# A two-layer attention kernel: the row of maxima made by VectorE's block transposition, and four waits and loads placed elsewhere

## The edit

The row of maxima: the matmul with the identity (R, `max_row`) and the identity itself go. VectorE transposes the 128 x 32 copy of the maxima in blocks of 32 x 32 and copies the result; four DMAs, one for each block of 32 queries, write it into the row. M and R change places in ORDER, so all steps are alike. TensorE waits for the second head's score codes when it first uses them, not ahead of the first pair. The next x is loaded near the end of the last pair, not at its beginning. The third weight chunk is loaded at the end of the round before (once more than it is used), for the first round ahead of the copies to DRAM. VectorE begins the first statistics without a wait for the constants.

```diff
-ORDER = ["SSMABC"] * LATE + ["SSARBCM", "SSABMC"] + ["SSMABC"] * 3
+ORDER = ["SSMABC"] * STEPS
...
-        idt = sb("idt", [P, P])
-        rowf = sb("rowf", [SET * STEPS, P], F32R)
+        turned = sb("turned", [P, SET * STEPS])
+        rowf = sb("rowf", [P, SET * STEPS], F32R)
...
@@ SyncE, pair
-                else:
-                    sp.wait_ge(pv_done, STEPS * (HEADS * lb + 6) + PROBS)
-                    sp.wait_ge(copied, 16 * (lb + 2))
-                    sp.dma_start(xT[:, :, :], state[bass.ds(lb + 1, 1)].rearrange("a (m p) s -> p (a m) s", p=P)).then_inc(x_loaded, 16)
...
                     load_set(1, p + 1)
                 else:
+                    sp.wait_ge(pv_done, STEPS * (HEADS * lb + 6) + PROBS)
+                    sp.wait_ge(copied, 16 * (lb + 2))
+                    sp.dma_start(xT[:, :, :], state[bass.ds(lb + 1, 1)].rearrange("a (m p) s -> p (a m) s", p=P)).then_inc(x_loaded, 16)
                     load_chunk(lb, lb // B, QKV_CHUNKS + 2)
...
             load_chunk(0, 0, 0)
-            for dst, src in ((memb, member), (membt, member_t), (idt, ident)):
+            for dst, src in ((memb, member), (membt, member_t)):
                 sp.dma_start(dst[tuple([slice(None)] * len(dst.shape))], src).then_inc(consts, 16)
             load_chunk(0, 0, 1)
+            load_chunk(0, 0, 2)
...
-                load_chunk(lb, layer, 2)
...
+                load_chunk(lb + 1, following, 2)
             sp.wait_ge(stored, 32 * CT * LAYERS * B + 16)
+            sp.wait_ge(w_loaded[0], 16 * (CHUNKS // 2 * LAYERS * B + 2))
...
@@ TensorE
-                if j == 0 and not start:
-                    pe.wait_ge(row_ready, n)
...
-            def max_row(n):
-                pe.wait_ge(max_spread, n + 1)
-                pe.matmul(ps[0:SET * STEPS, 4, 0:P], nmax_all[:, :, :].rearrange("p v t -> p (v t)"), idt[:, :],
-                          start=True, stop=True).then_inc(row_done, 1)
...
                         elif what == "S":
                             if not (last_pair and f == 2):
+                                if p == 0 and t + AHEAD == STEPS and part == 0:
+                                    pe.wait_ge(score_codes[1], 16 * (lb + 1))
...
-                    if (d, k) == (4, 3):
-                        max_row(n0)
...
-                pe.wait_ge(score_codes[1], 16 * (lb + 1))
...
@@ ScalarE, load_row
-                act.dma_start(R[MAX_ROW:MAX_ROW + 1, SET * e * S:SET * (e + 1) * S].bitcast(F32),
-                              rowf[:, :].bitcast(F32)).then_inc(row_loaded[e], 16)
+                to = R[MAX_ROW:MAX_ROW + 1, SET * e * S:SET * (e + 1) * S].bitcast(F32).rearrange("o (t n) -> o t n", n=P)
+                for b in range(P // HW):
+                    rows = slice(b * HW, (b + 1) * HW)
+                    act.dma_start(to[:, :, rows], rowf[rows, :].bitcast(F32)).then_inc(row_loaded[e], 16)
...
@@ VectorE, row
-                dve.wait_ge(row_done, n + 1)
-
-                dve.wait_ge(row_loaded[1 - e], 16 * (g + 1))
-                dve.tensor_copy(rowf[:, :], ps[0:SET * STEPS, 4, 0:P]).then_inc(row_ready, 1)
+                dve.wait_ge(max_spread, n + 1)
+
+                dve.transpose(turned[:, :], nmax_all[:, :, :].rearrange("p v t -> p (v t)")).then_inc(row_turned, 1)
+                dve.wait_ge(row_turned, n + 1)
+
+                dve.wait_ge(row_loaded[1 - e], 64 * (g + 1))
+                dve.tensor_copy(rowf[:, :], turned[:, :]).then_inc(row_ready, 1)
...
-            dve.wait_ge(consts, 48)
             for c in range(CT):
                 dve.wait_ge(first_loaded[c], 16)
                 x_stats(0, c, first_x)
```

More of the change, by code:

```diff
@@ L62, with two_layers @@
 LATE = 3
-ORDER = ["SSMABC"] * LATE + ["SSARBCM", "SSABMC"] + ["SSMABC"] * 3
-def two_layers(nc, x, wqkv, wproj, qk_bias, v_bias, proj_bias, by_row, by_col, code_max, code_score, ident, member, member_t,
+ORDER = ["SSMABC"] * STEPS
+def two_layers(nc, x, wqkv, wproj, qk_bias, v_bias, proj_bias, by_row, by_col, code_max, code_score, member, member_t,
                result):
@@ L215, in two_layers @@
         max_spread = sem("max_spread")
-        row_done = sem("row_done")
+        row_turned = sem("row_turned")
         row_ready = sem("row_ready")
@@ L387, in pair @@
                     load_max_ops(1, p + 1)
-                else:
-                    sp.wait_ge(pv_done, STEPS * (HEADS * lb + 6) + PROBS)
-                    sp.sem_inc(gate, 1)
-                    sp.wait_ge(copied, 16 * (lb + 2))
-                    sp.sem_inc(gate, 1)
-                    sp.dma_start(xT[:, :, :], state[bass.ds(lb + 1, 1)].rearrange("a (m p) s -> p (a m) s", p=P)).then_inc(x_loaded, 16)
                 if not first:
@@ L418, in pair @@
                 else:
+                    sp.wait_ge(pv_done, STEPS * (HEADS * lb + 6) + PROBS)
+                    sp.sem_inc(gate, 1)
+                    sp.wait_ge(copied, 16 * (lb + 2))
+                    sp.sem_inc(gate, 1)
+                    sp.dma_start(xT[:, :, :], state[bass.ds(lb + 1, 1)].rearrange("a (m p) s -> p (a m) s", p=P)).then_inc(x_loaded, 16)
                     load_chunk(lb, lb // B, QKV_CHUNKS + 2)
             load_chunk(0, 0, 0)
-            for dst, src in ((memb, member), (membt, member_t), (idt, ident)):
+            for dst, src in ((memb, member), (membt, member_t)):
                 sp.dma_start(dst[tuple([slice(None)] * len(dst.shape))], src).then_inc(consts, 16)
             load_chunk(0, 0, 1)
+            load_chunk(0, 0, 2)
             sp.wait_ge(xs_ready, CT)
@@ L562, in scores @@
                         pe.wait_ge(score_ops[e], 48 * (g + 1))
-                        pe.wait_ge(row_loaded[e], 16 * (g + 1 + e))
+                        pe.wait_ge(row_loaded[e], 64 * (g + 1 + e))
                     if u in (0, 2):
@@ L610, in pair @@
                             if not (last_pair and f == 2):
+                                if p == 0 and t + AHEAD == STEPS and part == 0:
+                                    pe.wait_ge(score_codes[1], 16 * (lb + 1))
                                 scores(f % 2, g + f // 2, 2 * g + f, (t + AHEAD) % STEPS, s + AHEAD, part)
                                 part += 1
-                        elif what == "R":
-                            if not (last_pair and e == 1):
-                                max_row(n + 1)
                         else:
@@ L638, in group_spread @@
                 last.then_inc(norm_pe, 1)
-            pe.wait_ge(consts, 48)
+            pe.wait_ge(consts, 32)
             for value in range(2):
@@ L926, in _ @@
                                    (stored, 16), (sum_stored[0], 16), (sum_stored[1], 16), (out_moved, 16), (an_ready, 1),
-                                   (stage_stored[0], 16), (stage_stored[1], 16), (row_loaded[1], 16)):
+                                   (stage_stored[0], 16), (stage_stored[1], 16), (row_loaded[1], 64)):
                 dve.sem_inc(ring_sem, free)
@@ L1223 @@
         "code_score": np.ascontiguousarray(code_score[1::2]),
-        "ident": np.eye(P, dtype=np.float32),
         "member": np.ascontiguousarray(member.reshape(CT, P, GROUPS).transpose(1, 0, 2)) / np.float32(C // GROUPS),
```

## What the kernel has to compute

```python
def layer(x, Wqkv, bqkv, Wproj, bproj, rel_pos_h, rel_pos_w):   # B=4, S=1024 tokens, 12 heads of 64
    h = group_norm(x, 32 groups)                # statistics over all tokens and 24 channels
    q, k, v = split_heads(h @ Wqkv + bqkv)      # layer 0 has no bqkv
    rel_h = einsum('bhwc,hkc->bhwk', q, Rh)     # Rh, Rw gathered from rel_pos_h, rel_pos_w
    rel_w = einsum('bhwc,wkc->bhwk', q, Rw)
    scores = q @ k.T * 64 ** -0.5 + rel_h[..., :, None] + rel_w[..., None, :]
    out = softmax(scores) @ v
    return x + out @ Wproj + bproj
```

## Where the time went without the edit

| what | value |
|---|---|
| time, median of 3 | 4238.63 us |
| profiled execution: time, span | 4231.75 us, 4230.0 us |
| TensorE busy | 4068.8 us, 96%; granted clock 0.987 |
| VectorE, ScalarE, GpSimd busy | 2748.8 us (65%), 2085.1 us (49%), 367.3 us (9%) |
| VectorE, one maximum (L932), one low part (L949) | 1221 ns, 1237 ns, 768 times each |
| ScalarE, the two exponentials (L789, L792) | 1028 ns, 1023 ns, 768 times each |
| DMA, bias rows from `r_scratch`: issue to landing | 5.4 us, 576 times |

### One profiled run, no edit

One profiled execution on the slowest core, in us unless ns is written; L12 is line 12 of the kernel. 1 busy time (PEld: TensorE's weight loads), 2 busy tenths in 40 slices (PEclk: granted clock), 3 DMA queues, 4 the chain that ended last, 5 costly groups with the idle time before them and its releaser, 6 DMA issues.

```text
span 4230.0 us, 59733 instructions
## 1 busy us (share of the span) xinstructions
PE 4068.8 (96%) x19504; PEld 3082.7 (73%) x19504; DVE 2748.8 (65%) x2717; ACT 2085.1 (49%) x2248; POOL 367.3 (9%) x119
## 2 busy tenths in 40 slices
PE   6999999999999999999999999999999999999999
PEld 5966689666896668866688667886678866788666
DVE  4378743887538874388654886548864488645885
ACT  1256622666226652266532764327642366523664
POOL 2100021000210011100121001110011100111001
PEclk9999999999999999999999999999999999999999
DMA  6566556665566655766556664566655666566665
GB/s 241 221 196 191 181 213 233 182 196 169 205 246 184 188 163 218 249 179 192 165 219 237 192 191 162 215 225 196 188 182 216 220 192 176 183 229 218 187 185 175
DMA packets 285124, 845.86 MB, mean 200 GB/s; under 512 B 50232, under 2 KB 128824, under 8 KB 263840
## 3 DMA queue, kind: packets, MB, share of 16 engines
q1 hardware_dynamic: 280240, 840.53, 60.7%
q10 hardware_dynamic: 4608, 1.58, 0.1%
HBM read 625.70 MB, written 235.14 MB: 204 GB/s over the span
## 4 chain that ended last, share of the span: by engine, by line
PE 71%; DMA 8%; issue 7%; DVE 7%; SPq 4%; ACT 3%; DVEq 0%; POOL 0%; ACTq 0%; POOLq 0%
PE ps L519 12%; PE ps L521 11%; PE ps L520 11%; PE ps L551 6%; PE ps L590 5%; PE ps L575 5%; PE ps L596 5%; DMA R<-r_scratch 5%; PE ps L591 5%; PE ps L577 5%; PE ps L670 4%; DVE R L949 3%; DVE nmax L932 1%; SPq L318 1%; DVE attn L956 1%
## 5 line engine op out<-in xcount | busy, mean ns | idle before, releaser
L932 DVE TENSOR_REDUCE nmax<-ps 128x1 f32<-128x1024 f32 x768 | 937.8, 1221 | 305.0 <-PE ps L551 300.4
L789 ACT ACTIVATE p<-ps 128x1024 f32<-128x1024 f32 x768 | 789.5, 1028 | 657.8 <-PE ps L577 657.3
L949 DVE TENSOR_TENSOR R<-p,R 128x1024 fp32r<-128x1024 f32 x768 | 949.4, 1237 | 168.2 <-ACT R L792 161.1
L519 PE MATMUL ps<-R 128*128 128x512 f32 (+1 forms) x2880 | 1013.4, 352 | 16.5 <-POOL R L1154 5.9
L521 PE MATMUL ps<-R 128*128 128x512 f32 (+1 forms) x2880 | 1005.4, 349 | 0.0
L520 PE MATMUL ps<-R 128*128 128x512 f32 (+1 forms) x2880 | 1005.1, 349 | 0.0
L792 ACT ACTIVATE R<-ps 128x1024 fp32r<-128x1024 f32 x768 | 785.7, 1023 | 0.0
L1154 POOL TENSOR_TENSOR R<-wraw,R 128x1536 fp32r<-128x1536 f32 x97 | 360.4, 3715 | 3692.5 <-ACT R L780 3692.5
L519 PEld LDWEIGHTS ps<-R 128*128 128x128 f32 x2880 | 548.6, 190 | 96.3 <-DVE R L1027 8.1
L590 PE MATMUL ps<-R,V 128*65 128x512 f32 x1536 | 613.6, 399 | 2.8 <-ACT attn L780 1.9
L591 PE MATMUL ps<-R,V 128*64 128x512 f32 x1536 | 608.8, 396 | 0.0
(11 more groups left out here) (58 smaller groups left out, 2241.2 us busy)
## 6 DMA issues: line engine op xcount, KB each, us to landing
R<-q_scratch SPq DMA_DIRECT2D x96, 1024.0 KB, 6.8
R<-r_scratch SPq DMA_DIRECT2D x576, 128.0 KB, 5.4
wraw<-in_wqkv SPq DMA_DIRECT2D x74, 768.0 KB, 5.2
q_scratch<-R SPq DMA_DIRECT2D x48, 1024.0 KB, 4.5
k_scratch<-R SPq DMA_DIRECT2D x48, 1024.0 KB, 5.0
r_scratch<-R SPq DMA_DIRECT2D x48, 1024.0 KB, 5.6
R<-k_scratch SPq DMA_DIRECT2D x192, 256.0 KB, 4.0
R<-k_scratch SPq DMA_DIRECT2D x96, 512.0 KB, 5.6
```

Source lines behind the costliest of these rows:

```text
L519: pe.matmul(out, a[0], b[0], start=first, stop=False)
L789: act.activation(p32[:, u % 2, :], D(u % 2), ACT.Exp, scale=SCALE).then_inc(probs_ready, 1)
L932: dve.tensor_reduce(nmax[:, e, j:j + 1], D(1) if spare and j % 2 else D(2), AX_X, ALU.max, negate=True).then_inc(max_taken, 1)
L949: dve.tensor_tensor(Pl[u % PROBS], p32[:, u % 2, :], Ph[u % PROBS], ALU.subtract).then_inc(lo_ready, 1)
```

## Expected

The prediction took TensorE, busy 96% of the span, to set the time: 4238.6 - 47 (row matmuls) - 28 (codes wait) - 5 (start) + 2 (extra weight load) = 4160.6 us, stated as 4160 us, range 4140 to 4182.

## On the chip

New time over old: 0.9709, so faster.

The kernel after takes 4105.39 us (median of 4 runs, 4103.59 to 4106.86), the kernel before 4236.36 us (median of 4). The ratio is 0.9709, 95% interval 0.9686 to 0.9732: 131 us less, where 78 us were forecast. The profiled executions are 4230.0 and 4101.5 us long, a difference of 128.5 us.

The account below looks back on a forecast made before the run.

Parts of the forecast that it names:

- The row matmul: Row matmul in TensorE's stream, one for each of 96 heads: 0.49 us more than without it, so 47 us go.
- the replacement: Transposition, copy and four row DMAs beside a head's 2.78 us step of matmuls: VectorE and ScalarE take it in, VectorE barely.
- the sum stopped at TensorE's own stream: Whole-kernel estimate: time moves by what leaves TensorE's stream or its waits; 4238.6 - 47 - 28 - 5 + 2 = 4160.6 us.
- The wait for the codes: TensorE's wait for the second head's codes, 36.2 us in eight places, moves six steps later: 28 us net gained.
- the unready exponentials: After the codes wait moves, first exponentials are not ready: 8 us comes back, about 1 us at each of eight places.
- The next x: Later 3 MB load, with about 15 us of matmuls and 20 us more of projection before group sums: no change.
- The first statistics without the wait for the identity: At the start, VectorE's 9.64 us identity wait goes and statistics run tile by tile as x lands: 5 us gained.
- The extra weight load at the end: Third weight chunk's additional load at the kernel's end: adds some 2 us.
- The rival to the forecast: Transposition, semaphore and four ScalarE issues delay matmuls 1.5 us in 96 heads: 144 us back, about 4305 us; slower 0.04.

## Looking back

### Why the prediction was right in its direction and too small by 53 us

**The main cause.** The kernel is 131 us faster because three costs of TensorE fell together: its own matmuls for the row (about 50 us), its wait for the second head's score codes with the low clock at it (31 us in waits, net of what came back, and most of 20 us of low clock), and its wait for bias rows (27 us), which no line of the change names. From the first score to the last product with v the sum over eight rounds went from 2287.1 to 2170.9 us. Start by start, those 116.2 us are 46.2 us of row matmuls and their neighbours, 61.8 us of waits ahead of scores (codes 31, bias rows 27, the row itself 3.6), 20.4 us of low clock, less 12.2 us more of waits for maxima and for the first product of the last head. The first stage's matmuls begin 8.4 us earlier, 4.0 us are gained in the v stage, where the first row stood, 2.7 us in q, k and the projection, and 2.7 us are lost at the end.

**The row matmul was priced right.** The prediction took 0.49 us for each of 96, 47 us, from the distance between its neighbours' starts; 50 us went (46.2 in the pairs, 4.0 ahead of them). VectorE and ScalarE did take in the replacement: transposition 0.20 us, copy 0.18 us.

**The step that failed most: the sum stopped at TensorE's own stream and the one wait that the change names.** The prediction looked at VectorE only for whether it could keep up, and had no term for the wait for bias rows, 39.7 us in the waits of the kernel before. With the maxima's tile at its old place at the end of step 3, VectorE idled 1.15 us there (in the pair looked at) and came late to the reciprocals of the softmax sums. SyncE, which issues in one order, stores and reloads these, and only then loads the next head's operands and the bias rows that TensorE needs for the scores at step 12 of a pair. With all steps in the plain order SSMABC the reciprocals come 1.0 us earlier and the bias rows are issued 1.0 us earlier, in 32 places, and TensorE's pauses at step 12 fell from 44.5 to 17.7 us. Three runs show the chain. With only the reciprocals moved ahead of the row's copy in the kernel before, and nothing removed, the pauses fell from 44.5 to 0.8 us and the time to 0.9878 (0.9835 to 0.9922) of before; there the bias rows were issued 1.0 us earlier and landed 5.3 and not 7.4 us after their issue, so shorter transfers had a part too. With the row part of the change alone (transposition, four row DMAs, plain order) the pauses fell to 26.0 us and the time was 4182.6 us; with the same part but the maxima's tiles at their old places in the steps they stayed at 46.2 us and it was 4218.0 us. So 18 of the 27 us come with the order of the steps. The other 9 us stay open: with the whole change but x loaded early TensorE's wait for bias rows was 21.9 us, with the row part alone 21.4 us, and with the whole change 14.1 us, though x moved alone in the kernel before did not shorten it (42.3 us, 39.7 before).

**The wait for the codes was mis-sized.** The prediction took 36.2 us for TensorE's wait for the second head's score codes and gave 8 us back as the unready exponentials: 28 us. The waits alone came to 31 us. What it left out is the clock: at each of these waits of about 4.5 us the granted clock fell to 1.2 GHz, 40.8 us in all, and the starts stood 0.43 us apart and not 0.23. These spells and 10.2 us of others between the heads' matmuls cost 20.4 us before and nothing after. With that wait alone moved to where the codes are first used, the part from the first score to the last product was 40.9 us shorter, and the kernel took 4191.1 and not 4240.6 us.

**The next x was called neutral, and that holds only alone.** With the load of the next x moved alone in the kernel before, the ratio was 1.0017 (1.0004 to 1.0030). But beside the four row DMAs it matters. Behind the early x a row DMA lands in 5.4 to 5.6 us and not in 2, be it one or four; the one of the kernel before was almost in time (TensorE waited 3.6 us in all), and the last of four is issued some 2 us later. With the load put back early in the kernel after, TensorE waited 20.5 us in eight places for the row, and the time was 4122.4 us, 17 us more (15 us by the ratios to before). The prediction checked whether x would arrive in time, and not what its 3 MB held up.

**The start and the end.** The first statistics without the wait for the identity were put at 5 us; the first matmul of the q stage came 8.4 us earlier, and what TensorE now waits for at the start is the landing of a table of group members (`membt`, 14.8 us). The extra weight load at the end was put at 2 us and cost 2.7. No run changed one of these two, or the place of the third weight chunk, alone.

**The rival to the forecast fell.** The strongest way to a slower kernel was that VectorE and ScalarE would hold up the matmuls by 1.5 us in each head. TensorE's waits for maxima rose from 11.9 to 28.2 us in all, 0.17 us for each of 96 heads.

### What to carry to other kernels

When a change frees a lagging engine by a microsecond, follow what that engine releases: one short instruction in its stream can gate an issuing engine that works in one order, and all that is queued behind it. A wait of some microseconds on a busy TensorE can be worth more than its own length, by what the clock loses at it, so look at the granted clock around each long wait. A part of a change that is worth nothing alone can be worth some 15 us beside another, when that one splits a small transfer in four and this one takes a large transfer out of its way.

### What the runs showed of the hardware

- At waits of 4.5 us on average (36.2 us in eight places) TensorE's clock stood at 1.2 GHz for 3.4 to 6.8 us each time, with matmuls 0.43 us apart. Of the 28 waits for bias rows, three of 1.8 to 2.2 us had such a spell behind them, and the longest, of 3.0 us, had none.
- VectorE's transposition of 128 x 32 fp32 in blocks took 0.20 us.
- ScalarE needed 0.61 us (median) to issue one row DMA of the four; these DMAs landed in 1.9 us with no x under way and in 5.6 us when 3 MB of x had been issued 2.9 us ahead of them.
